# A graph network's edge loop: five products of a group spread over three turns, with a second buffer for the last silu

**Profiler page.** How to read it: one execution, slowest core, us unless ns; L and a number is a source line. 1 busy time by engine, 2 the same in 40 slices (tenths; PEclk the granted TensorE clock), 3 DMA queues, 4 the chain that set the end, 5 groups by cost and what they waited for, 6 DMA issues and landing times. The chain is left out here.

```text
span 6159.9 us, 77269 instructions
## 1 busy us (share of the span) xinstructions
PE 3684.4 (60%) x16362; PEld 2754.2 (45%) x16363; DVE 2437.0 (40%) x7283; ACT 1598.0 (26%) x4213; POOL 3420.9 (56%) x3664
## 2 busy tenths in 40 slices
PE   7677776776766777676899633333333444444443
PEld 5444544444444544444688533333332444443443
DVE  5444444444444444444223622112222544444446
ACT  3333333333333333333466511111111000000000
POOL 2555555555555555555567466666666555555555
PEclk8888888888888888888999865555555776667666
DMA  7322332332332323232599111111111333332333
GB/s 202 102 91 94 99 101 93 96 101 90 96 100 91 99 91 97 92 100 95 178 289 293 44 43 43 44 43 42 43 44 56 89 81 80 82 81 74 80 81 86
DMA packets 466367, 589.69 MB, mean 96 GB/s; under 512 B 71696, under 2 KB 387088, under 8 KB 466320
## 3 DMA queue, kind: packets, MB, share of 16 engines
q0 software_dynamic: 128512, 318.04, 16.6%
q1 hardware_dynamic: 337808, 271.12, 15.1%
HBM read 392.20 MB, written 196.67 MB: 96 GB/s over the span
## 5 line engine op out<-in xcount | busy, mean ns | idle before, releaser
L520 POOL DMA_INDIRECT s_rows<-arena,adr x784 | 769.5, 982 | 1155.2 <-issue 1128.7
L945 PE MATMUL ps<-f3s,arena 128*128 128x256 f32 x3136 | 924.8, 460 | 343.2 <-ACT arena L633 331.3
L573 POOL DMA_INDIRECT arena<-x_half,idx x832 | 800.9, 963 | 581.7 <-DVE idx L1496 305.8
L560 POOL DMA_INDIRECT d_rows<-arena,adr x832 | 816.9, 982 | 534.4 <-ACT adr L757 245.2
L945 PEld LDWEIGHTS ps<-f3s,arena 128*128 128x128 f32 x3136 | 725.1, 237 | 484.7 <-issue 328.7
L512 POOL DMA_INDIRECT arena<-y_rows,idx x784 | 757.6, 966 | 308.9 <-issue 237.4
L1119 PE MATMUL ps<-arena 128*128 128x128 f32 x1664 | 364.1, 386 | 766.4 <-DVE arena L1503 506.9
L934 PE MATMUL ps<-arena,f2s 128*128 128x512 f32 x1568 | 719.0, 602 | 0.0
L1119 PEld LDWEIGHTS ps<-arena 128*128 128x128 f32 x1664 | 312.8, 281 | 811.1 <-issue 810.5
L1330 DVE TENSOR_TENSOR arena<-arena,ps 128x512 f32<-128x512 f32 x392 | 269.1, 686 | 825.7 <-PE ps L945 399.7
L1455 DVE TENSOR_TENSOR arena<-rec,ps 128x512 f32<-128x512 f32 x208 | 142.9, 687 | 977.9 <-remote 845.5
(11 more groups left out here) (217 smaller groups left out, 5532.7 us busy)
## 6 DMA issues: line engine op xcount, KB each, us to landing
arena<-s_rows SPq DMA_DIRECT2D x104, 1048.0 KB, 5.7
arena<-d_rows SPq DMA_DIRECT2D x52, 1040.0 KB
arena<-wrow SPq DMA_DIRECT2D x392, 64.0 KB
arena<-env_row SPq DMA_DIRECT2D x392, 64.0 KB
d_rows<-arena,adr POOLq DMA_INDIRECT x832
arena<-x_half,idx POOLq DMA_INDIRECT x832
s_rows<-tpl_s SPq DMA_DIRECT2D x98, 131.0 KB
arena<-y_rows,idx POOLq DMA_INDIRECT x784
```

What stands on the lines that cost most here:

```text
L520: pool.indirect_dma_start(s_rows, bass.IndirectOffsetOnAxis(ap=adr[b][:, t:t + 1], axis=0), msg[b][:, t, :], None).then_inc(scattered[b], 16)
L560: pool.indirect_dma_start(d_rows, bass.IndirectOffsetOnAxis(ap=adr[b][:, t:t + 1], axis=0), drow[b][:, t, :], None).then_inc(scattered_d[b ...
L573: pool.indirect_dma_start(gath2[b][:, t, :], None, x1_half, bass.IndirectOffsetOnAxis(ap=idx[b % 4][:, t:t + 1], axis=0)).then_inc(gathere ...
L945: last = mm(o, s3[:, k, t * P:(t + 1) * P], f3s[:, k, :], start=False, stop=False, skip_group_check=True)
```

**Old kernel.**

| what | before |
|---|---|
| device time, median of 3 runs (range) | 6074.43 us (6072.81 to 6118.61) |
| profiled execution: its time, its span | 6161.62 us, 6159.9 us |
| TensorE products busy, share of the span | 3684.4 us, 60% |
| GpSimd busy | 3420.9 us, 56% |
| VectorE busy | 2437.0 us, 40% |
| ScalarE busy | 1598.0 us, 26% |
| mean granted TensorE clock | 0.765 |
| from 1300 to 1800 us: TensorE, GpSimd, VectorE, ScalarE busy | 357.80, 262.16, 206.40, 178.69 us |
| from 1300 to 1800 us: granted clock, share of DMA | 0.84, 0.30 |

**Task.**

```python
env = 0.5 * (cos(d * pi / CUTOFF) + 1.0) * (d < CUTOFF)
rbf = exp(-0.5 * ((d[:, None] - centers) / (abs(widths) + EPS_W)) ** 2)
r = silu((rbf * env[:, None]) @ rbf_w1 + rbf_b1) @ rbf_w2 + rbf_b2
W = silu(r @ filt_w1 + filt_b1)
W = silu(W @ filt_w2 + filt_b2) @ filt_w3 + filt_b3
msg = (x[col] @ node_w + node_b) * W
agg = segment_sum(msg, row, num_segments=N)
h = x + agg
out = layernorm(h) * ln_g + ln_b
x = layernorm(x + out * sigmoid(out @ gate_w + gate_b))
# a second layer: weighted means of one half of x over dst, of the other half over src, and a layernorm
```

**Patch.** TensorE's turn now goes through layer 4 of group g, layers 2 and 3 of group g+1, layer 1 of group g+2 and layer 5 of group g-1. ScalarE and VectorE follow that order: the squares and tanhs of the distances are made three groups ahead, the radial basis comes first in VectorE's turn, and the one-hots, three groups ahead, come last. The bias copy for group g-1 lies between the two halves of the silu of layer 4, whose output has two buffers in place of one; two waits are added, one that guards these buffers and one that guards layer 4's PSUM banks.

```diff
-        s3 = take(2, GT * P)
+        s3 = [take(2, GT * P) for _ in range(2)]
...
-            def silu3(g):
-                for m in range(2):
-                    act.wait_ge(l4_mm, 2 * g + m + 1)
-                    A(s3[:, m, :], ps[:, 3 + m, :], ACT.Silu, bias=col[:, 5 + m:6 + m]).then_inc(s3_done, 1)
+            def silu3(g, b, m):
+                if m == 0 and not (fixed(g) and g < 2):
+                    act.wait_ge(l5_mm, 2 * g - 2)
+                act.wait_ge(l4_mm, 2 * g + m + 1)
+                A(s3[b % 2][:, m, :], ps[:, 3 + m, :], ACT.Silu, bias=col[:, 5 + m:6 + m]).then_inc(s3_done, 1)
...
             def act_group(g, q, b):
-                silu2(g)
+                silu3(g, b, 0)
+                if not (fixed(g) and g == 0):
+                    bias_in(g - 1)
+                silu3(g, b, 1)
+                if ahead(g, 1):
+                    silu2(g + 1)
                 if ahead(g, 2):
-                    radial(g + 2, q + (b + 2) // 4, (b + 2) % 4)
+                    silu1(g + 2, b)
+                if ahead(g, 3):
+                    radial(g + 3, q + (b + 3) // 4, (b + 3) % 4)
                 if ahead(g, 4):
                     stage_idx(g + 4, q + 1, b)
                 if ahead(g, 1):
                     stage_rec(g + 1, q + (b + 1) // 4, (b + 1) % 4)
-                    silu1(g + 1, (b + 1) % 4)
-                bias_in(g)
-                silu3(g)
...
             def layer4(g):
                 pe.wait_ge(s2_done, 2 * g + 2)
+                if not (fixed(g) and g == 0):
+                    pe.wait_ge(s3_done, 2 * g)
...
             def pe_group(g, q, b):
-                layer23(g, b)
+                layer4(g)
+                if ahead(g, 1):
+                    layer23(g + 1, b + 1)
                 if ahead(g, 2):
                     rank_step(g + 2, b, 0)
+                    layer1(g + 2, b)
                 if not (fixed(g) and g == 0):
-                    layer5(g - 1)
+                    layer5(g - 1, b + 1)
                 if ahead(g, 2):
                     rank_step(g + 2, b, 1)
-                if ahead(g, 1):
-                    layer1(g + 1, b + 1)
-                layer4(g)
...
             def dve_group(g, q, b):
                 if ahead(g, 2):
-                    one_hot_rank(g + 2, b)
+                    radial_basis(g + 2, b + 2)
                     product(g + 2, b, 0)
                 if not (fixed(g) and g == 0):
-                    messages(g - 1, q + (b + 3) // 4 - 1, (b + 3) % 4, 0)
-                if ahead(g, 2):
-                    radial_basis(g + 2, b + 2)
-                if not (fixed(g) and g == 0):
-                    messages(g - 1, q + (b + 3) // 4 - 1, (b + 3) % 4, 1)
+                    for h in range(2):
+                        messages(g - 1, q + (b + 3) // 4 - 1, (b + 3) % 4, h)
                 if ahead(g, 2):
                     product(g + 2, b, 1)
                     ranked(g + 2, b)
+                if ahead(g, 3):
+                    one_hot_rank(g + 3, b + 1)
```

More of the change, by code:

```diff
@@ L232, in build @@
         hot_a, hot_c = take(EC // 16, 8, 16, dt=bf16), take(8, EC, dt=bf16)
-        assert at <= EC * 6 + 4 * GT * H + 4 * GT * RW + 4 * 2 * GW + 9 * GW + 4 * GT * P
+        assert at <= EC * 6 + 4 * GT * H + 4 * GT * RW + 4 * 2 * GW + 9 * GW + 2 * GT * P
         ps = ctx.enter_context(nc.psum_tensor("ps", [P, 8, 512], f32))
@@ L677, in _ @@
             silu1(0, 0)
+            silu1(1, 1)
+            silu2(0)
+            radial(2, 0, 2)
             loop(act, act_group, G0, 4, 4, 4)
+            bias_in(G0 - 1)
             def one_hot(g, q, b):
@@ L936, in layer4, with layer5 @@
                     last.then_inc(l4_mm, 1)
-            def layer5(g):
+            def layer5(g, b):
                 pe.wait_ge(s3_done, 2 * g + 2)
@@ L944, in layer5 @@
                     for k in range(2):
-                        last = mm(o, s3[:, k, t * P:(t + 1) * P], f3s[:, k, :], start=False, stop=False,
+                        last = mm(o, s3[b % 2][:, k, t * P:(t + 1) * P], f3s[:, k, :], start=False, stop=False,
                                   skip_group_check=True)
@@ L971, in _ @@
                     rank_step(g, g, h)
+            pe.wait_ge(s1_done, 1)
+            layer1(1, 1)
+            layer23(0, 0)
             loop(pe, pe_group, G0, 4, 4, 4)
-            layer5(G0 - 1)
+            layer5(G0 - 1, G0 - 1)
             pe.wait_ge(msg_done, 2 * G0)
@@ L1345, in dve_group @@
                     ranked(g + 2, b)
+                if ahead(g, 3):
+                    one_hot_rank(g + 3, b + 1)
             radial_basis(0, 0)
+            radial_basis(1, 1)
             for g in range(2):
@@ L1352, in _ @@
                 ranked(g, g)
-                if g == 0:
-                    radial_basis(1, 1)
+            one_hot_rank(2, 2)
             loop(dve, dve_group, G0, 4, 4, 4)
```

**Estimate beforehand.** It took waiting between engines, not TensorE's or GpSimd's work, to bound the edge loop: an estimated 12.5 us a group instead of 14.9, 196 x 2.4 us = 470 us less, so 5,600 us, within 5,330 to 5,960 us 8 times in 10.

**Outcome.** Change in run time: -4.5%.

| | before | after |
|---|---|---|
| device time, median | 6086.5 us | 5836.0 us |
| ratio to before, 95% interval | | 0.9546 (0.9502 to 0.9591) |
| profiled execution: its time, its span | 6161.62 us, 6159.9 us | 5830.09 us, 5828.3 us |
| granted clock, 1300 to 1800 us | 0.84 | 0.88 |
| mean time of a group in the edge loop | 14.84 us | 13.29 us |

The kernel is faster by 4.5%. The mean time of a group is the distance from one reciprocal of the radial basis to the next, over the loop without its first two distances; 193 x 1.55 us = 299 us of the 332 us between the spans, and some 30 us more lie behind the loop, where the change touches nothing. The medians lie only 250 us apart, as the profiled execution of the kernel before took 75 us more than its median.

A forecast was written before the change was run, and what follows sets the result against it.

The forecast's parts named there:

- TensorE's products (9.14 us a turn when unbroken): Edge loop: fourth-layer products come 9.14 us apart when TensorE runs without a gap, so TensorE does not need 14.9 us.
- GpSimd's eight transfers (10.2 us): Edge loop: 4 x 0.98 + 4 x 0.97 us, and 8 x 0.30 us between them, a floor of 10.2 us a group.
- late answers: Edge loop: consumers start late behind products; a turn between them covers a few microseconds, the longest, about 10 us, only partly.
- a wait of ScalarE ahead of layer 4's silu: Fourth-layer products recorded from 1502.37 get their silu only at 1515.52, after 8.56 us of idle ScalarE.
- The saving of 2.4 us a group: Edge loop: an estimated 12.5 us a group instead of 14.9; 196 x 2.4 us = 470 us less.
- VectorE's tight chain: Ahead of layer 1: product, rank, one-hot and radial basis take about 5 us, beside some 5 us of products.
- The prediction's way to the other side: Bias copy and radial basis become new waits; 0.4 us a group more, 6,150 us; slower by over 1% had chance 0.08.

**Why the prediction was right, and where it missed.**

The forecast was 5,600 us, from 5,330 to 5,960; the time was 5,836 us against 6,086 us.

- **The direction and what pays: right.** It said that neither TensorE's products (9.14 us a turn when unbroken) nor GpSimd's eight transfers (10.2 us) set the 14.9 us of a group, that late answers do, and that a turn between product and consumer covers them. The main cause of the gain is this: **TensorE's semaphore signals are held while GpSimd issues an unbroken row of more than about four indirect transfers, and come only when the row is drained; the change ends the long groups that this made.** In the kernel before, 72% of TensorE's signals near those transfers were over 1 us late. Where two rows of eight joined, signals were out for 10 us and more, and 50 of 193 groups took 18 us or more, 22.4 us in the mean; after the change there is none, and the mean group falls from 14.84 to 13.29 us, though the other groups grew from 12.2 to 13.3 us. With GpSimd paused after every four transfers no signal was late (0.01 us in the median, with all the transfers). With the gathers left out few were, a group took 9.9 us, and the new order gained only 44 us (5151.6 against 5195.8 us).
- **What is not shown.** That the new order gains nothing without late signals is argued, not isolated. With GpSimd paused after every four transfers the new order took 6448.0 us against 6403.9 us for the old, but the pauses alone then set 16.1 us a group; without the gathers GpSimd's load was halved too.
- **Whose wait it was: taken as given.** The prediction built on a wait of ScalarE ahead of layer 4's silu, 8.56 us, as a late answer, and had no reason for it. The product's modelled end lay 11.3 us ahead of its recorded signal (1504.25 and 1515.50 us), and the silu began 0.02 us behind that signal.
- **The saving of 2.4 us a group: mis-sized, it was 1.55 us in the profiled executions** (250 us between the medians, where 470 us were forecast). The step that failed is that answers late by a few microseconds would be covered. Layer 5's signals are not: in the kernel after, 73% of the 210 near transfers were over 1 us late, 2.1 us in the median. In the turn read, the second one came 2.1 us after its modelled end (1534.93 to 1537.03 us). From it runs a closed chain: message, product, rank, one-hots and radial basis (1523.94 to 1529.33 us, 5.4 us), layer 1 (0.5 us), layer 5 (5.1 us, part of it near half clock behind the wait), the 2.1 us again, and 0.26 us from the signal to the next message: 13.35 us from message to message (1523.94 to 1537.29 us). As an estimate, without the late signal and with layer 5 at 3.69 us in place of 5.30 us it would be 13.3 - 2.1 - 1.6 = 9.6 us. With the gathers left out a group took 9.67 us, but TensorE's own products filled 97% of the time there, so this doesn't confirm the chain.
- **VectorE's tight chain: seen, but not its part.** The prediction put this chain, product, rank, one-hot and radial basis ahead of layer 1, at about 5 us beside 5 us of products. It does leave 1.6 us a group of waiting ahead of layer 1, but removing that wait, with the radial basis made a turn ahead, took 6022.5 us: GpSimd went from one row into the next within 1 us in 31 of 158 cases, and 39 groups took 18 us or more. In the kernel after it did so in 12 of 169. The timelines read so: in the kernel after, the message that starts the next row mostly waits itself for the drained row (signal 1537.03, message 1537.29, next row 1539.00 us), so most rows begin after a pause of about 3.4 us, and the next products' signals fall into the first four transfers. That this lock is what keeps the turn even is a reading; no run isolated it. The prediction had nothing of it, and as far as the gain rests on it, its coming out right was luck.
- **The bias copy: no new wait.** Layer 5 waited 13.1 us in 1,800 us for anything. The prediction's way to the other side, in which the bias copy and the radial basis become waits as dear as what is saved (6,150 us), did not come about; but with layer 1 put back behind layer 5 the copy did turn into a wait (131.7 us in 1,600 us), and the kernel took 6070.0 us.

The two moves of TensorE do not add up: with layer 5 a turn later and layer 1 left behind it the ratio to the kernel before was 0.9906, with layer 1 moved and nothing else 0.9881, with the whole change 0.9546.

**What to carry to other kernels.**

When a consumer starts late behind a producer that the profile shows as done, look at the recorded semaphore and at what GpSimd issues at that moment, before moving work between engines. Look at the spread of the turns too, and not only at their mean: here a quarter of the groups held all of the gain. A deeper pipeline pays by what it covers: with few or no late signals the same reordering was worth 44 us at half of GpSimd's transfers and cost 44 us with pauses between them. And an idle time is not free to remove: here taking out a wait of 1.6 us a group let more of GpSimd's rows join, and gave back 2.9 of the 4.5% (ratios 0.9837 and 0.9546).

**What the runs showed of the hardware.**

- TensorE's signals, and none of ScalarE's or VectorE's, are held by rows of GpSimd's indirect transfers: in the kernel before, medians of 0.01 to 0.12 us up to the fourth transfer, 5.5 us at the fifth. Gathers and scatters are alike (6132.3 us with eight scatters, ratio 0.9996). Pausing until each four have landed ends it (0 of 449 late). Whether the signal is held or the last write to PSUM is, and what in the transfers does it, stays open.
- The Trainium skill, Perfetto Trace Analysis, section "Tensor Engine Instruction (MATMUL, LD_WEIGHTS)", says that the end in the profile is an estimate, and that the semaphore is pushed only when PSUM has acknowledged all bytes. The trace agrees that a record can end long before its signal: 0.01 us with no transfer near, about 10 us under two joined rows.
- The Trainium skill, SBUF — State Buffer, section "SBUF: two separate sides", says that engine ports and DMA ports cannot contend with each other, and that on the engine side TensorE never waits on anyone. The trace does not speak against it: in the kernel before, layer 4's eight products took 3.60 us from 1502.37 us, inside a row, and 3.60 us from 1525.50 us, where the next row began only at 1527.14 us. What came late by 10 us and more was the signal, and no run says where on the chip it was held.
- A wait of 1.94 us in a turn was followed by some 4 us at 0.54 and 0.60 of the full clock, so layer 5 took 5.30 us in place of 3.69 us: 1.6 us on top of the wait itself. From 300 to 2550 us, 167 groups, the granted clock of the kernel after fell to its half level 110 times.
